# An expert stage written out on ScalarE and VectorE, and another order of GpSimd's indirect transfers

## What was changed

ACT and DVE have all 41 steps of the expert stage written out, so they have no loop there. PE keeps its loop. POOL used to issue `row_a` of tile 4, `row_s` of tiles 2 and 3, and then in each step `row_a` of tile s, `row_s` of tile s and the output of tile s-4. Now it issues in each step `row_a` of tile s, `row_s` of tile s-2 and the output of tile s-4, from s = 4 on, and two more `row_s` at the end.

```diff
@@ ACT and DVE, each @@
-            for k in range(4):
-                step_c(k, 0)
-            with act.Fori(0, (ST - 4) // 4) as i:
-                for k in range(4, 8):
-                    step_c(k, i)
-            for k in range(ST // 4 * 4, ST + 2):
+            for k in range(ST + 2):
                 step_c(k, 0)
@@ POOL @@
             gather_s(0)
             gather_s(1)
-            gather_a(4)
-            gather_s(2)
-            gather_s(3)
...
             for s in range(4, ST):
-                if s > 4:
-                    gather_a(s)
+                gather_a(s)
+                gather_s(s - 2)
+                scatter(s - 4)
+            for s in range(ST - 2, ST):
                 gather_s(s)
-                scatter(s - 4)
             for s in range(ST - 4, ST):
                 scatter(s)
```

## What the kernel has to compute

```python
xn = _layernorm(x, axis=-1)
s = _L0_attn_ref(xn, ...)                      # 0 or 1 for each element
# _L0_ffn_ref(xn, ...):
xr = _rms_norm(xn, scale)
ids = jnp.argmin(_dist2(xr, centroids), axis=-1)
for e in range(8):
    h = jnp.einsum('bsd,dh->bsh', xr, up_w[e])         # 256 -> 1024
    a, g = jnp.split(h, 2, axis=-1)
    y = jnp.einsum('bsh,hd->bsd', a * silu(g), down_w[e])  # 512 -> 256
    out = jnp.where((ids == e)[..., None], y, out)
g = _silu(out + xn)
x = x + s * g
```

## Where the time went without the edit

| | before |
|---|---|
| median of three runs | 378.81 us |
| profiled execution, its time | 379.37 us |
| profiled execution, its span | 377.6 us |
| PE busy | 356.3 us (94%) |
| DVE busy | 305.4 us (81%) |
| ACT busy | 240.7 us (64%) |
| POOL busy | 232.7 us (62%) |
| chain of waits: PE | 73% |
| chain of waits: DMA | 4% |
| chain of waits: another core or an unknown queue | 2% |
| L1390 on DVE, 39 times: idle before it | 2.0 us, of it 1.8 us "remote" |
| instruction queues q8 and q14, in the whole run | 12 and 17 packets |

### Profiler output for the unedited kernel

One profiled execution on the slowest core, in us unless ns is written; L12 is line 12 of the kernel. 1 busy time (PEld: TensorE's weight loads), 2 busy tenths in 40 slices (PEclk: granted clock), 3 DMA queues, 4 the chain that ended last, 5 costly groups with the idle time before them and its releaser, 6 DMA issues.

```text
span 377.6 us, 9198 instructions
## 1 busy us (share of the span) xinstructions
PE 356.3 (94%) x2463; PEld 300.8 (80%) x2464; DVE 305.4 (81%) x783; ACT 240.7 (64%) x646; POOL 232.7 (62%) x295
## 2 busy tenths in 40 slices
PE   7999999999999999989977999999999999999992
PEld 4778888888877888867756888888888888888881
DVE  6989999998877798988648777778888777778874
ACT  5498899888956497865425656555555556555561
POOL 4877777877621169674664666666666666666642
PEclk9999999999999999999999999999999999999999
DMA  7596667555199634364131223222223233222000
GB/s 234 178 303 175 211 194 248 194 163 159 57 175 218 196 97 126 117 195 119 51 99 51 68 58 97 80 70 87 78 83 90 74 97 89 78 90 64 28 17 0
DMA packets 31921, 45.42 MB, mean 120 GB/s; under 512 B 4161, under 2 KB 25858, under 8 KB 31764
## 3 DMA queue, kind: packets, MB, share of 16 engines
q1 hardware_dynamic: 25248, 29.73, 27.0%
q0 software_dynamic: 6416, 15.26, 14.1%
q10 hardware_dynamic: 228, 0.10, 0.1%
HBM read 36.84 MB, written 15.63 MB: 139 GB/s over the span
## 4 chain that ended last, share of the span: by engine, by line
PE 73%; DVE 9%; POOL 4%; issue 4%; DMA 4%; ACT 2%; another core or an unknown queue 2%; ACTq 0%; POOLq 0%; DVEq 0%
PE bank L705 23%; PE bank L508 16%; PE bank L724 13%; PE bank L688 4%; PE bank L622 3%; PE bank L583 3%; DMA row_a<-rows_a,slot_id 3%; PE bank L677 3%; PE bank L487 2%; PE bank L586 2%; DVE up_lo L1309 1%; PE bank L522 1%; POOL pv L1515 1%; PE bank L526 1%
## 5 line engine op out<-in xcount | busy, mean ns | idle before, releaser
L1379 DVE TENSOR_TENSOR d_lo<-down_sb,d_hi 128x1024 fp32r<-128x1024 f32 x38 | 46.6, 1225 | 29.2 <-ACT d_hi L938 28.3
L1524 POOL DMA_INDIRECT row_a<-rows_a,slot_id x39 | 40.4, 1036 | 46.7 <-DVE e_o L1361 29.7
L938 ACT ACTIVATE d_hi<-down_sb 128x1024 fp32r x38 | 40.3, 1060 | 41.9 <-PE bank L724 20.0
L1577 POOL DMA_INDIRECT out_x<-e_o,slot_id x39 | 44.4, 1139 | 19.4 <-issue 14.4
L705 PE MATMUL bank<-up_hi,e_xh 128*128 x156 | 51.9, 414 | 0.5 <-ACT e_xh L909 0.5
L1530 POOL DMA_INDIRECT row_s<-rows_s,slot_id x39 | 41.0, 1051 | 16.0 <-issue 11.6
L705 PE MATMUL bank<-up_hi,e_xl 128*128 x156 | 48.5, 392 | 1.0 <-DVE e_xl L1320 1.0
L705 PE MATMUL bank<-up_lo,e_xh 128*128 x156 | 48.4, 391 | 0.0
L909 ACT ACTIVATE e_xh<-bank 128x256 fp32r<-128x256 f32 x39 | 15.0, 384 | 44.1 <-PE bank L677 20.7
L831 ACT ACTIVATE junk<-bank 128x256 bf16<-128x256 f32 x96 | 35.4, 378 | 2.9 <-PE bank L508 2.7
L508 PE MATMUL bank<-w_hi,x_hi 128*128 128x264 f32 (+1 forms) x128 | 35.5, 359 | 0.0
(11 more groups left out here) (243 smaller groups left out, 973.6 us busy)
## 6 DMA issues: line engine op xcount, KB each, us to landing
up_raw<-in_up_w SPq DMA_DIRECT2D x16, 512.0 KB, 4.3
rows_a<-xn SPq DMA_DIRECT2D x32, 129.0 KB, 2.4
rows_a<-in_x SPq DMA_DIRECT2D x8, 512.0 KB, 12.7
xs<-in_x SPq DMA_DIRECT2D x7, 512.0 KB, 3.8
down_sb<-in_down_w SPq DMA_DIRECT2D x5, 512.0 KB, 5.9
rows_s<-s_out SPq DMA_DIRECT2D x8, 256.0 KB, 2.8
down_sb<-in_down_w SPq DMA_DIRECT2D x6, 256.0 KB, 5.8
blk_tab<-in_blocks SPq DMA_DIRECT2D x1, 1024.0 KB, 6.9
```

The lines of the kernel that those rows point to most:

```text
L938: act.activation(d_hi[:, :, :], down_sb[:, bass.ds(e, 1), :, :].rearrange("p a c n -> p (a c) n"), ACT.Copy).then_inc(d_high, 1)
L1379: V.tensor_tensor(d_lo[:, :, :], down_sb[:, bass.ds(e, 1), :, :].rearrange("p a c n -> p (a c) n"), (d_hi if k < ST else d_end)[:, :, :].b ...
L1524: G.indirect_dma_start(row_a[s % 4][:, :], None, rows_a, bass.IndirectOffsetOnAxis(ap=slot_id[:, s:s + 1], axis=0), bounds_check=N - 1, oo ...
L1577: G.indirect_dma_start(out, bass.IndirectOffsetOnAxis(ap=slot_id[:, s:s + 1], axis=0), e_o[s % 4][:, :], None, bounds_check=N - 1, oob_is_ ...
```

## Timing with the edit

The kernel now needs 1.2% less time.

The median after the change is 374.45 us (374.0 to 374.81, four runs). The kernel before had 378.76 us on the same chip (378.45 to 380.95, four runs). The ratio is 0.9875, with a 95% interval of 0.984 to 0.991: 4.3 us or 1.25% faster. Two executions of the experiments had a lower granted clock and are left out of all medians and ranges: 583.1 us with one fetch of spikes put back, and 393.84 us of the kernel before beside it.

What follows compares the result with a forecast made beforehand. The prediction took TensorE to bound the expert stage. Of 7.5 us excess at its entry, 1.1 stays, leaving 6.4; 0.7 comes back, so 378.8 - 5.7 = 373.1 us, between 370.5 and 376.0.

Steps and rivals of the forecast that it cites:

- The excess lies at the entry of the expert stage: From 180.86 to 207.94 us TensorE's four steps take 27.08 us instead of 19.6, an excess of 7.5 us.
- The rows of tile 4 stay late: At the entry, tile 4's rows come about a microsecond late, their buffer freed late; 1.1 us stays.
- The rows of tile 5 are asked for in time, worth 2.05 us: At the entry, POOL's new order requests tile 5's rows earlier, so TensorE's 2.05 us idle goes.
- The loops' entry costs the rest, as a fetch of code: First loop round: "remote" waits, ACT 3.62 us, DVE up to 2, are code fetches and go without the loop; about 4.3 us.
- The even part doesn't change, at 4.90 us a tile: Steady expert stage: TensorE bounds it at 4.90 us a tile; at most a few tenths of a microsecond gained.
- 0.7 us come back as a wait for rows: At the entry, row fetches have little slack, so about 0.7 us of the 6.4 us gain returns as waiting.
- More code comes late: ACT and DVE's longer code is fetched late four more times, about 3 us each: 385 us; slower by over 1%, chance 0.04.

## Review

### Why the prediction was right in its time and wrong in one of its causes

**The main cause.** The kernel became 4.3 us faster because POOL asks for the rows of tile 5 in time. In the old order three fetches of spikes and one output stood between the requests for tiles 4 and 5, and TensorE, in three traces of that order, idled 2.05 to 2.84 us until the rows of tile 5 were there. With the new order alone, and the loops of ACT and DVE kept, the kernel took 374.99 us against 374.45 with everything and 378.95 before. With the loops written out alone it took 378.35 us. With one fetch of spikes put back ahead of tile 5, TensorE waited 0.69 us and the kernel took 375.0 us on another chip, where the kernel before took 379.0.

**The excess lies at the entry of the expert stage.** Right. The four steps from the up product of tile 3 to that of tile 7 went from 27.08 to 21.10 us. The two profiled executions reach the first of them at the same time (180.86 and 180.96 us) and have the same even part.

**The rows of tile 4 stay late.** Right: TensorE waited 0.85 us for them before and waits 0.87 us after. The sum put 1.1 us for it.

**The rows of tile 5 are asked for in time, worth 2.05 us.** The mechanism is right, and its size was taken too small. GpSimd's request for them moved from 188.39 to 186.39 us, and TensorE's wait went. But in a second trace of the kernel before the wait was 2.84 us, and with only the loops written out it was 2.75 us: the request itself takes 1.84 and 1.88 us in these two and 1.04 us in the first. In the second trace the clock fell after the wait as well, so that TensorE took 3.10 us from the start of turning the rows of tile 5 to that tile's up product, at a granted clock of 0.50 for most of it, where it took 2.06 us at 1.00 with the loops written out: 1.04 us more. So this term is worth 3 to 4 us: 3.0 us in the four steps of the traces with the loops written out (24.14 against 21.10), and by the medians 3.9 us with the loops written out (378.35 against 374.45) and 4.0 us with the loops kept (378.95 against 374.99).

**The loops' entry costs the rest, as a fetch of code.** The prediction took four waits of ACT and DVE, of 1.82 to 3.62 us, whose releaser the profile can't name ("remote"), for the fetch of code at the entry of their loops. Wrong; this is the step that failed. The sum gave it about 4.3 of its 6.4 us. With both loops in place and POOL's new order there was no such wait, and the kernel took 374.99 us; with the full change and a loop entered at step 12 there was none, and it took 374.58 us; and a second trace of the unchanged kernel before had none either. What I took for a constant of the program was an event of one execution. The first trace of the kernel before has around it:

```profile
186.86 0.70 PE L705 MATMUL bank<-up_hi,e_xh 128*128 x2
...
190.13 0.69 ACT L953 ACTIVATE e_h<-bank,row_a 128x512 f32<-128x512 f32 x1 [0.85 <-PE bank L705]
...
192.99 0.75 DVE L1390 SCALAR_TENSOR_TENSOR e_h<-bank,row_a,e_h 128x512 f32<-128x512 f32 x1 [1.82 <-remote]
...
197.48 0.42 DVE L1375 TENSOR_TENSOR e_z<-bank,row_a 128x256 f32<-128x256 f32 x1 [2.21 <-remote]
197.49 1.06 ACT L938 ACTIVATE d_hi<-down_sb 128x1024 fp32r x1 [2.67 <-remote]
```

Two signs were there: ACT and DVE came out of their last such wait at 197.49 and 197.48 us, within 10 ns, as two engines would that wait for the same third; and no packet of an instruction queue moved between 188 and 198 us. The releasers that fit are TensorE's results, which by its modelled ends were there 2.1 to 3.7 us earlier. And they were late before the wait for tile 5: ACT began on the first half of tile 4's up product (L953) 190.13 - 186.86 = 3.27 us after that product began, with TensorE named as releaser, where it is 188.71 - 186.97 = 1.74 us in the kernel after and 189.25 - 187.50 = 1.75 us in the second trace of the kernel before. So it could be a TensorE that ran at about half speed from the up product of tile 4 on, against its granted clock, which reads 1.00 there; then it also stood still for less than the 2.05 us of its record. The Trainium skill has TensorE's ends in the profile as an estimate ("Perfetto Trace Analysis", Tensor Engine Instruction); in this trace ACT began 2.1 us after such an end (194.43 against 192.34 us). A slow TensorE is argued and was not shown, and what the remote waits were stays open.

**The even part doesn't change, at 4.90 us a tile.** Right that it doesn't change, wrong in the figure and in what sets it. Two neighbouring tiles near the end gave 4.90, but over 22 tiles it is 5.03 us before and 5.05 after. TensorE's own work doesn't hold it but a ring: a tile's output frees its buffer, GpSimd asks for new rows, they land 3.4 us later, and TensorE waits for them. With the second half of each row left out of the fetch in the kernel after, the rows landed in 2.9 us, TensorE's load waits there fell from 7.7 to 0.7 us, the period to 4.91 us, and the kernel took 370.18 us. With 5.03 for 4.90 the excess at the entry is 27.08 - 4 x 5.03 = 7.0 us, not 7.5.

**0.7 us come back as a wait for rows.** Small, as forecast, but not to be told apart. Of the four steps after the change the third took 4.89 us and the fourth 5.22 us, and steps as long as the fourth come all through the even part, by the ring.

**The time.** 373.1 us was forecast and 374.45 measured, and that it came so close is in part luck. The two errors had opposite signs: the loops were charged about 4.3 us that they don't cost, and the late request was charged 2.05 us where it costs 3 to 4. The gain forecast, 5.7 us, is close to the 5.4 us between the two profiled spans (377.6 and 372.2), since both rest on the first trace with its remote waits; the median gained 4.3 us.

**More code comes late.** The strongest way to a slower kernel, 385 us by late fetches of the written-out code, did not happen: the packets of the instruction queue q14 went from 17 to 23, and the trace after has no remote wait.

**What stays open.** Whether writing out the loops does anything. Alone it gave a ratio of 0.998 to the kernel before (0.995 to 1.0009). On top of POOL's order the kernel went from 374.99 to 374.45 us, with single runs that overlap (374.64 to 375.8 and 374.0 to 374.81). Writing them out also makes DVE wait for the earlier output (`sent`) in every step and not in two of four, and the two weren't tried apart.

### What to carry to other kernels

In a queue that issues in order, put the transfer that TensorE waits for next ahead of those that are needed later; here one transfer more ahead of it cost 0.69 us of waiting, and two more cost 2.05 to 2.84 us, once with a lower clock on top. When a trace shows a wait with no name, trace the unchanged kernel a second time before building a theory on it, and look whether two engines leave it at the same moment: that points at a third that both wait for, though here it was not shown. Take the period of an even part over many tiles: here two neighbours hid that the ring over a buffer, and not the busiest engine, sets it.

### What the runs showed of the hardware

- TensorE's granted clock fell to 0.50 in one trace with an idle of 2.84 us, when TensorE had just begun to work again; the four microseconds from 194 to 198 us read 0.58, 0.50, 0.50 and 0.72. In another trace it stayed at 1.00 after 2.75 us. Four matmuls that turn the hidden rows took 1.05 us at 0.50 and 0.60 us at 1.00. The kernel before spread from 376.35 to 381.44 us in 13 runs, the full change, whose longest idle there is 0.87 us, from 374.0 to 374.81 in four; that the clock makes this spread is not shown.
- An indirect fetch of 128 rows kept POOL 1.0 us as a rule and 1.8 us now and then: the request for tile 5 in two traces of the old order (1.84 and 1.88 us), and the fetch of spikes behind that request in the trace with one fetch of spikes put back (1.78 us). Why is open.
- Fetching 258 of 514 columns of a row made the fetch land in 2.9 instead of 3.4 us. By proportion about 1 us of the 3.4 would go with the bytes, an estimate from these two figures.
- Entering a hardware loop on ACT and DVE made no wait of their own in three traces: with POOL's new order and the loops kept, with the loops from step 12 on, and in the second trace of the kernel before.
